# First queries and keys in two token halves, modulation columns by transposes, moved pieces, banks and picks, and a last tile of two halves, in a two-layer transformer with modulated norms on eight cores

## Chip, cores and metric

One Trainium2 chip, 8 cores, one program on all of them. The time is the device time of the slowest core in microseconds (us). Engines as in the profile: PE is TensorE, PEld its weight loads, DVE VectorE, ACT ScalarE, POOL GpSimd, SP SyncE, which only issues DMAs here.

## What is computed

Two layers over x (4 samples, 512 tokens, 512 features), each with a modulation from a small vector c, an attention, and a mixture of low-rank experts:

```python
mod = (silu(c) @ wmod).reshape(4, 6, 1, 512)       # sa, ca, ga, sb, cb, gb
ga, gb = sign(g) * maximum(abs(g), 0.25)           # for both gates
h = layernorm(x) * (1 + ca) + sa
x = x + ga * attention(h)
h = layernorm(x) * (1 + cb) + sb
x = x + gb * ffn(h)
```

Attention of layer 0 has 8 heads of width 8; that of layer 1 has 32 query and 8 key heads of width 16 and is causal. The ffn is `h @ W + b` plus 8 experts of rank 16, weighted in layer 0 by a router and in layer 1 by a softmax over products of per-expert queries and keys.

## The kernel before

A pair of cores takes one sample: each makes keys and values of all 512 tokens, and from layer 1 on only its own 256 tokens' queries and outputs. Tokens go in tiles of 128 (TT = 4 of all, UT = 2 of the own), features in chunks of 128 (CH = 4). SyncE loads the weights in one long list of DMAs.

The work of every engine is an order written out by hand. The eight PSUM banks are named X0 to X2, K0 to K2, T and A. `job_table` (line 85) lists every use of a bank, a job, in the order of use, with the number of its reads; `free`, `filled` and `drained` turn that into waits on two semaphores a bank.

Start. Four token tiles are normalised and turned (`turned0`); products with the identity (`keep_clock`, line 1180) fill in on TensorE, and modulation sums of pair 0 come between. ScalarE copies the sums to `raw`, `first_columns` turns them into columns (TensorE at line 1171, ScalarE at line 635), and hT is scaled. `qk0` (line 1307) makes the queries and keys of layer 0 in one bank, ScalarE takes the high part (line 687), VectorE the low part (line 930), and TensorE stacks both (lines 1208 and 1211), with a block of values (line 1314) between.

The attention of layer 0 runs over 32 units, one head and one tile of keys each. A unit on TensorE is a key-major score product (`e0`, line 1266; ScalarE takes the exponential at line 712), query-major products that run ahead (`x0`, line 1248; VectorE takes their maxima at line 955), every fourth unit products with the values (line 1285), and what `BETWEEN0` names: `pm`, a piece of modulation pair 1, which holds the gate of layer 0's attention and ffn; `mx`, the maxima turned (line 1256) and then copied by ScalarE; `ms`, a whole modulation sum (line 1158); `pk`, output strips turned (line 1295). `ROWS_OUT0` says behind which unit's exponential ScalarE issues a modulation row to DRAM (line 371), from where SyncE broadcasts it to all partitions (line 380).

The gates go through `pm` (TensorE), `mod_rows` (ScalarE, line 627), `bounded_gates` (GpSimd, lines 512 to 518), `rows_out` (ScalarE) and `rows_to_all` (SyncE); then GpSimd makes, in this order, the gated output weights (line 522), four gated chunks of the base weights, their split in high and low parts (lines 529, 532), the gated wB, the gated bias (line 525), the split of A (lines 552, 554), and `deviation(1, 0)` (lines 496, 498): the inverse deviation of the first token tile of the next norm, from VectorE's statistics (lines 846, 848).

Behind the attention TensorE makes the output products (`projected0`, line 1379), the turned tiles of the next norm (`turned`, line 1204), the base products of the ffn (`base_high0`, `base_low0`, lines 1394, 1395, 1400), the experts (lines 1407 to 1411), the turned expert weights (`weighted_turned`, line 1447) and their low-rank products (`low_rank0`, line 1454).

The attention of layer 1 runs over 48 units likewise: `key_major1` (lines 1572, 1574; exponential at line 813), `query_major1` (line 1553; maxima at line 1090), values (line 1592), strips turned (line 1601), and `BETWEEN1`: `q` queries (line 1502), `sk` and `sq` stacks, `mx` maxima turned (line 1561), `tr` outputs turned (line 1610). `DIVIDED1` says behind which query-major score VectorE divides a key head's output by its sums (lines 975, 977).

The last tile, token tile 1 of the last ffn, is summed in one bank, `y3.1`; VectorE adds it to the residual in two halves (line 1140) and SyncE stores each (line 468).

## Time and profile before

| | us |
|---|---|
| median of 3 runs | 201.06 (200.07 to 201.09) |
| the profiled execution, its own time | 201.28 |
| its span, slowest core (7) | 199.4 |

| engine | busy us | share |
|---|---|---|
| PE | 182.0 | 91% |
| PEld | 124.9 | 63% |
| DVE | 114.2 | 57% |
| ACT | 94.7 | 47% |
| POOL | 78.7 | 39% |

A row of a timeline has the start in us from the span's start, the duration in us, engine, line, operation, output <- input by the program's names, shape, and the number of instructions merged; in brackets how long the engine was idle before and what ended that. SPq and ACTq are DMA issues of SyncE and ScalarE. Times are those of core 7 where no other core is named.

### The profile page before, as it was taken

The page shows a single profiled execution, that of the slowest core. Times are in us where ns is not written, and L with a number is a line of the kernel's source. Part 1 is how long each engine was busy: PE and PEld are TensorE (multiplying, and loading weights), DVE is VectorE, ACT ScalarE, POOL GpSimd, SP SyncE. Part 2 cuts the span into 40 slices and gives each one's busy share as a digit, 9 for nine tenths or more (in the row PEclk, how much of TensorE's full clock was granted, in tenths as well). Part 3 has the DMA queues.
Part 4 walks back from the last instruction along what each step waited for, and adds up shares of the span by engine and source line. Part 5 has one row for each costly group of instructions (what it writes and reads, how often), then busy time and mean ns, then how long its engine had stood idle before and what let it go on. Part 6 is the DMA issues. An engine that isn't in the chain of part 4 may idle for free. (4 is left out here: it accounts for less than half of the span.)

```text
span 199.4 us, 3754 instructions; the slowest of 8 cores (197.1 to 199.4 us)
## 1 busy us (share of the span) xinstructions
PE 182.0 (91%) x1378; PEld 124.9 (63%) x1378; DVE 114.2 (57%) x344; ACT 94.7 (47%) x184; POOL 78.7 (39%) x110
## 2 busy tenths in 40 slices
PE   3788999989989989999999899979999989999993
PEld 3646577455544358976598587657666666458871
DVE  0723179795840787589961794866774731155342
ACT  4914187646787243210213664846884767212210
POOL 7520000240699936204420000703999990316000
PEclk9996999999999999999999999999999999999999
DMA  6999699405999993591159400029300300000002
GB/s 146 267 290 324 212 288 322 137 12 120 329 330 209 194 232 124 121 260 40 56 109 274 148 0 0 3 58 217 99 0 2 91 17 3 0 0 3 0 0 105
DMA packets 13907, 25.64 MB, mean 129 GB/s; under 512 B 2029, under 2 KB 5121, under 8 KB 13890
## 3 DMA queue, kind: packets, MB, share of 16 engines
q1 hardware_dynamic: 13578, 25.39, 45.6%
q8 instruction: 11, 0.18, 0.4%
q10 hardware_dynamic: 312, 0.02, 0.1%
q14 instruction: 6, 0.05, 0.1%
HBM read 24.34 MB, written 0.54 MB: 125 GB/s over the span
## 5 line engine op out<-in xcount | busy, mean ns | idle before, releaser
L813 ACT ACTIVATE PR<-K 128x512 f32<-128x512 f32 (+2 forms) x48 | 23.5, 530 | 9.8 <-PE K L1574 9.5
L955 DVE TENSOR_REDUCE mpad<-X 128x1 f32<-128x512 f32 x32 | 20.3, 685 | 4.6 <-PE X L1248 4.5
L1090 DVE CUSTOM_DVE_ANT_0 war<-X,maskq 128x512 f32<-128x512 f32 (+3 forms) x32 | 15.0, 487 | 10.1 <-PE X L1553 10.1
L712 ACT ACTIVATE PR<-K 128x512 f32<-128x512 f32 x32 | 17.7, 601 | 6.3 <-PE K L1266 5.7
L1553 PE MATMUL X<-KS,QS 96*128 96x512 f32 (+2 forms) x48 | 19.2, 426 | 0.5 <-ACT KS L663 0.4
L1572 PE MATMUL K<-QS,KS 128*128 128x512 f32 (+2 forms) x48 | 19.2, 413 | 0.0
L1090 DVE CUSTOM_DVE_ANT_0 wqk<-X,maskq 128x512 f32<-128x512 f32 (+3 forms) x32 | 15.0, 489 | 3.4 <-PE X L1553 3.3
L1266 PE MATMUL K<-QS,KS 128*128 128x512 f32 x32 | 13.2, 442 | 0.6 <-ACT PR L712 0.6
L522 POOL TENSOR_TENSOR wbase<-wbase,gate 128x512 f32<-128x512 f32 x8 | 10.0, 1281 | 8.4 <-DMA gate<-mod_rows 8.4
L658 ACT ACTIVATE QS<-T 32x512 fp32r<-32x512 f32 (+1 forms) x17 | 10.1, 592 | 6.2 <-PE T L1561 3.6
L1248 PE MATMUL X<-KS,QS 96*128 96x512 f32 x32 | 12.2, 411 | 0.1
L1574 PE MATMUL K<-maskk,identb 128*128 128x128 bf16 (+1 forms) x48 | 11.9, 247 | 0.0
L1180 PE MATMUL K<-ident 128*128 128x128 f32 x44 | 8.7, 366 | 3.4 <-POOL mpad L486 3.4
L512 POOL TENSOR_SCALAR otok<-raw 128x256 f32<-128x256 f32 x1 | 1.1, 1097 | 27.2 <-ACT raw L627 27.2
L1180 PEld LDWEIGHTS K<-ident 128*128 128x128 f32 x44 | 7.9, 270 | 4.7 <-POOL mpad L486 3.4
L1592 PE MATMUL A<-PR,vals 128*32 128x256 f32 (+3 forms) x256 | 10.4, 302 | 0.5 <-ACT PR L813 0.3
L512 POOL TENSOR_SCALAR hT<-wv 128x256 f32<-128x256 f32 x1 | 1.1, 1082 | 23.2 <-PE A L1502 23.2
L1572 PEld LDWEIGHTS K<-QS,KS 128*128 128x128 f32 x48 | 9.1, 190 | 1.6 <-issue 0.6
L1592 PEld LDWEIGHTS A<-PR,vals 128*32 128x32 f32 x256 | 7.4, 109 | 4.3 <-DVE otok L977 1.7
L563 POOL TENSOR_TENSOR x<-x,gbias 128x512 f32<-128x512 f32 x4 | 5.2, 1290 | 12.4 <-DVE oT L1030 8.6
L532 POOL TENSOR_TENSOR w_lo<-wbase,w_hi 128x512 fp32r<-128x512 f32 x8 | 10.0, 1280 | 0.0
L1553 PEld LDWEIGHTS X<-KS,QS 96*128 96x128 f32 x48 | 8.9, 197 | 1.6 <-DVE mpad L1090 1.0
(286 smaller groups left out, 434.1 us busy)
## 6 DMA issues: line engine op xcount, KB each, us to landing
wmod<-in_wmod SPq DMA_DIRECT2D x10, 1024.0 KB, 10.9
wmod<-in_wmod SPq DMA_DIRECT2D x4, 512.0 KB, 8.8
wmod<-mod_rows SPq DMA_DIRECT2D x3, 512.0 KB, 5.7
x<-in_x SPq DMA_DIRECT2D x4, 256.0 KB, 3.8
wbase<-in_wbase SPq DMA_DIRECT2D x1, 1024.0 KB, 14.4
gate<-mod_rows SPq DMA_DIRECT2D x2, 512.0 KB, 6.4
wq<-in_wq SPq DMA_DIRECT2D x1, 1024.0 KB, 14.1
wo<-in_wo SPq DMA_DIRECT2D x4, 256.0 KB, 13.5
```

Source lines behind the costliest of these rows:

```text
L658: act.activation(dst, src, ACT.Copy).then_inc(drain(job), 1)
L712: act.activation(pr_slots[:, u % PR_SLOTS, :], bank(f"e0.{u}")[:, :], ACT.Exp).then_inc(drain(f"e0.{u}"), 1)
L813: act.activation(PR[:, kh % 2, o:o + w], bank(f"e1.{u}")[:, 0:w], ACT.Exp, scale=HD1 ** -0.5)\
L955: dve.tensor_reduce(maxima_of(s % 2, 0)[:, qt, k:k + 1], bank(job)[:, :], AX.X, ALU.max).then_inc(drain(job), 1)
L1090: dve.tensor_tensor_reduce(out=junk[n % 2][:, o:o + w], in0=bank(job)[:, o:o + w], in1=maskq[:, N - w:N], scale=1.0, scalar=-BIG, op0=ALU. ...
L1180: pe.matmul(bank(job)[:, 0:P], ident[:, :], ident[:, :], start=True, stop=True)
L1248: pe.matmul(bank(job)[:, :], QS0[0:STACK, h // 2, qt * P:(qt + 1) * P], KS[0:STACK, h, :], start=True, stop=True).then_inc(fill(job), 1)
L1266: pe.matmul(bank(job)[:, :], KS[:, h, kt * P:(kt + 1) * P], QS0[:, h // 2, :], start=True, stop=True)\
L1553: pe.matmul(bank(job)[:, 0:len(ks) * w].rearrange("p (k n) -> p k n", k=len(ks)), QS[0:STACK, g, pr, tq, :], KS[0:STACK, 2 * g + ks[0]:2 * ...
L1572: pe.matmul(dst, KS[:, kh, kt * P:(kt + 1) * P], QS[:, g, pr:pr + n_pr, kt:TT, :], start=True, stop=False)
L1574: pe.matmul(dst[:, :, 0, :], identb[:, :], maskk[:, None, :].to_broadcast([P, n_pr, 2 * OWN]), start=False, stop=True).then_inc(fill(job), 1)
L1592: mm = pe.matmul(dst, vals[:, at:at + STRIP], own, start=(kt == 0), stop=(kt == TT - 1))
```

## The change

1. `first_columns`: two 128x128 transposes replace two matmuls with a 4-column operand; ScalarE reads every 32nd column of the result.
2. `qk0` becomes `qk0.0` and `qk0.1`, 256 tokens each, in banks K1 and K2, with a copy by ScalarE and a difference by VectorE each; the values `v0` move from K2 to K1, the `keep_clock` products stay in K2.
3. `pm`: four pieces of one chunk behind units 3, 4, 5 and 6 (the last behind that unit's `mx`) in place of two of two chunks behind units 3 and 4. ScalarE copies the sum behind unit 6. `ROWS_OUT0` goes from units 8 and 10 to 10 and 11, the first `pk` from 23 to 25.
4. From score 24 (layer 0) and 36 (layer 1) on the key-major scores use X0 as a fourth bank.
5. `BETWEEN1`: most `sk`, `sq` and `mx` steps a unit later, some `q` pieces earlier. `DIVIDED1`: two scores earlier.
6. ffn of layer 0: `base_low0(2)` ahead of `weighted_turned(0)`, and `low_rank0(0)` between the halves of `base_high0(3)`.
7. The last tile as two halves of 256 columns in banks K0 and K2 (`y3.1`, `y3.2`), each added and stored by itself.

```diff
--- before.py
+++ after.py
@@ -72,14 +72,19 @@
-BETWEEN0 = [(3, "pm", 1, 0), (4, "pm", 1, 1), (6, "mx", 2), (9, "ms", 2),
-            (14, "mx", 3), (22, "mx", 4), (23, "pk", 0)]
-ROWS_OUT0 = {8: 1, 10: 2}
+BETWEEN0 = [(3, "pm", 1, 0), (4, "pm", 1, 1), (5, "pm", 1, 2), (6, "mx", 2), (6, "pm", 1, 3), (9, "ms", 2),
+            (14, "mx", 3), (22, "mx", 4), (25, "pk", 0)]
+ROWS_OUT0 = {10: 1, 11: 2}
 UNITS1 = KV * len(KM1)
-BETWEEN1 = [(0, "q", 2, 0), (1, "mx", 0, 1), (1, "q", 2, 1), (2, "q", 3, 0), (3, "q", 3, 1), (4, "sk", 1, 2), (6, "sq", 2, 0), (8, "mx", 1, 0),
-            (10, "mx", 1, 1), (12, "sq", 2, 1), (14, "sk", 1, 3), (16, "sq", 3, 0), (18, "mx", 2, 0), (20, "sq", 3, 1), (22, "mx", 2, 1),
-            (25, "ms", 5), (28, "tr", 0), (30, "mx", 3, 0), (34, "mx", 3, 1), (38, "tr", 1), (45, "tr", 2)]
+BETWEEN1 = [(0, "q", 2, 0), (1, "q", 2, 1), (1, "mx", 0, 1), (1, "q", 3, 0), (2, "q", 3, 1), (5, "sk", 1, 2), (7, "sq", 2, 0), (9, "mx", 1, 0),
+            (11, "mx", 1, 1), (13, "sq", 2, 1), (15, "sk", 1, 3), (17, "sq", 3, 0), (19, "mx", 2, 0), (21, "sq", 3, 1), (23, "mx", 2, 1),
+            (25, "ms", 5), (28, "tr", 0), (31, "mx", 3, 0), (34, "mx", 3, 1), (38, "tr", 1), (45, "tr", 2)]
+def score_bank(n, alone):
+    return f"K{n % 3}" if n < alone else ("K0", "K1", "K2", "X0")[(n - alone) % 4]
...
@@ -94,11 +99,12 @@
         add(f"t0.{c}", bank)
-    add("qk0", "K1", 2), add("v0", "K2")
+    add("qk0.0", "K1", 2), add("qk0.1", "K2", 2), add("v0", "K1")
     add("sq0.0", "T", 2), add("sk0.0", "A", 4), add("sk0.1", "K0", 4), add("sq0.1", "A", 2), add("ms1", "A")
         add(f"x0.{n}", f"X{n % 3}")
-        add(f"e0.{n}", f"K{n % 3}")
+    for n in range(STEPS * 2 * TT):
+        add(f"e0.{n}", score_bank(n, 24))
     add("mx0.0", "T"), add("mx0.1", "T")
...
@@ -125,7 +131,8 @@
         add(f"x1.{n}", f"X{(n + 1) % 3}", len(QM1[n % len(QM1)][2]))
-        add(f"e1.{n}", f"K{n % 3}")
+    for n in range(UNITS1):
+        add(f"e1.{n}", score_bank(n, 36))
     add("mx1.0.0", "T")
...
@@ -142,7 +149,7 @@
     add("ar1", "X2"), add("s0", "T", 2), add("s1", "X0", 2)
-    add("y3.0", "X1"), add("y3.1", "K0", 2), add("w3", "K1")
+    add("y3.0", "X1"), add("y3.1", "K0"), add("y3.2", "K2"), add("w3", "K1")
     return table
...
@@ -157,7 +164,7 @@
-DIVIDED1 = [n for n in (ahead1(6 * kh + 10) for kh in range(KV)) if n < STEPS * len(QM1)]
+DIVIDED1 = [n - 2 for n in (ahead1(6 * kh + 10) for kh in range(KV)) if n < STEPS * len(QM1)]
...
@@ -462,9 +469,8 @@
             for u in range(UT):
-                parts = column_parts(u)
-                for i, part in enumerate(parts):
-                    drained(sp, f"y3.{u}", len(parts) - 1 - i)
+                for i, part in enumerate(column_parts(u)):
+                    drained(sp, f"y3.{u + i}")
                     sp.dma_start(t["out"][u * P:(u + 1) * P, part], xq[:, u, part]).then_inc(ld["out"], 16)
...
@@ -630,7 +636,7 @@
                 filled(act, "mc0")
-                made = bank("mc0")[:, 0:2 * CH].rearrange("p (m k h) -> p m k h", k=2, h=2)
+                made = bank("mc0")[:, 0:2 * P].rearrange("p (m k h z) -> p m k h z", m=2, k=2, h=2)[:, :, :, :, 0]
                 for k in range(2):
...
@@ -683,8 +689,10 @@
                 modulated(c)
-            filled(act, "qk0")
-            act.activation(part_hi, bank("qk0")[:, :], ACT.Identity, bias=bqk).then_inc(drain("qk0"), 1)
+            for h in range(2):
+                filled(act, f"qk0.{h}")
+                act.activation(part_hi[:, h * HALF:(h + 1) * HALF], bank(f"qk0.{h}")[:, 0:HALF], ACT.Identity, bias=bqk)\
+                    .then_inc(drain(f"qk0.{h}"), 1)
             filled(act, "sk0.0")
...
@@ -716,7 +724,7 @@
                 between(BETWEEN0, u, {"ms": mod_rows, "mx": maxima0, "pk": lambda g: None,
-                                      "pm": lambda n, part: mod_rows(n) if part else None})
+                                      "pm": lambda n, part: mod_rows(n) if part == CH - 1 else None})
                 if u in ROWS_OUT0:
...
@@ -925,10 +933,12 @@
                     .then_inc(drain(f"t0.{c}"), 1)
-            filled(dve, "qk0")
-            drained(dve, "qk0", 1)
-            dve.scalar_tensor_tensor(out=part_lo, in0=bank("qk0")[:, :], scalar=bqk, in1=part_hi.bitcast(F32),
-                                     op0=ALU.add, op1=ALU.subtract).then_inc(drain("qk0"), 1)
+            for h in range(2):
+                at = slice(h * HALF, (h + 1) * HALF)
+                filled(dve, f"qk0.{h}")
+                drained(dve, f"qk0.{h}", 1)
+                dve.scalar_tensor_tensor(out=part_lo[:, at], in0=bank(f"qk0.{h}")[:, 0:HALF], scalar=bqk, in1=part_hi[:, at].bitcast(F32),
+                                         op0=ALU.add, op1=ALU.subtract).then_inc(drain(f"qk0.{h}"), 1)
             filled(dve, "sq0.0")
...
@@ -1135,9 +1145,11 @@
                 dve.wait_ge(s_xb, TT + u + 1)
-                filled(dve, f"y3.{u}")
-                for part in column_parts(u):
-                    dve.tensor_tensor(xq[:, u, part], xq[:, u, part], bank(f"y3.{u}")[:, part], ALU.add).then_inc(drain(f"y3.{u}"), 1)
+                for i, part in enumerate(column_parts(u)):
+                    job = f"y3.{u + i}"
+                    filled(dve, job)
+                    dve.tensor_tensor(xq[:, u, part], xq[:, u, part], bank(job)[:, 0:part.stop - part.start], ALU.add)\
+                        .then_inc(drain(job), 1)
...
@@ -1168,8 +1180,7 @@
                 for m in range(2):
-                    mm = pe.matmul(bank("mc0")[:, m * 4:(m + 1) * 4], modraw[0][:, m * P:(m + 1) * P],
-                                   ident[:, :].rearrange("p (j z) -> p j z", z=STRIP)[:, :, 0], start=True, stop=True)
+                    mm = pe.transpose(bank("mc0")[:, m * P:(m + 1) * P], modraw[0][:, m * P:(m + 1) * P], ident[:, :])
                 mm.then_inc(fill("mc0"), 1)
...
@@ -1296,16 +1307,18 @@
             pe.wait_ge(s_init, 10)
-            keep_clock("v0", 12)
+            keep_clock("qk0.1", 12)
             turned0()
             first_columns()
-            keep_clock("v0", 5)
+            keep_clock("qk0.1", 5)
             pe.wait_ge(ld["wqk0"], 16)
-            free(pe, "qk0")
-            for c in range(CH):
-                drained(pe, f"t0.{c}")
-                mm = pe.matmul(bank("qk0")[:, :], wqk0[:, c, :], hT[:, c, :], start=(c == 0), stop=(c == CH - 1))
-            mm.then_inc(fill("qk0"), 1)
+            for h in range(2):
+                free(pe, f"qk0.{h}")
+                for c in range(CH):
+                    drained(pe, f"t0.{c}")
+                    mm = pe.matmul(bank(f"qk0.{h}")[:, 0:HALF], wqk0[:, c, :], hT[:, c, h * HALF:(h + 1) * HALF],
+                                   start=(c == 0), stop=(c == CH - 1))
+                mm.then_inc(fill(f"qk0.{h}"), 1)
             def value_block0(kt):
...
@@ -1321,11 +1334,11 @@
             first = [("sq0.0", Q_HI, Q_LO, 0), ("sk0.0", K_HI, K_LO, H0 * HD0)]
-            drained(pe, "qk0", 1)
+            drained(pe, "qk0.1", 1)
             for job, at_hi, _, rows in first:
                 stack_high(bank(job)[0:STACK, :], at_hi, rows, part_hi)
-            drained(pe, "qk0")
+            drained(pe, "qk0.1")
             for job, _, at_lo, rows in first:
...
@@ -1352,7 +1365,7 @@
                 between(BETWEEN0, u, {"ms": mod_sums, "mx": maxima_turned0,
-                                      "pm": lambda n, part: mod_sum(n, (2 * part, 2 * part + 1)),
+                                      "pm": lambda n, part: mod_sum(n, (part,)),
                                       "pk": strips_turned0})
...
@@ -1469,10 +1482,11 @@
             experts0(3)
+            base_low0(2)
             weighted_turned(0)
-            base_low0(2)
+            base_high0(3, (0, 1))
             low_rank0(0)
-            base_high0(3, (0, 1, 2, 3))
+            base_high0(3, (2, 3))
             base_low0(3)
...
@@ -1682,19 +1696,31 @@
             wide_low(bank("y3.0")[:, :], token_tile(0), h3L, w_hi, False)
+            last = [(bank(f"y3.{1 + i}")[:, 0:HALF], part) for i, part in enumerate(column_parts(1))]
+            def last_high(cs):
+                for c in cs:
+                    for w in (w_hi, w_lo):
+                        for dst, part in last:
+                            pe.matmul(dst, h3R[:, c, token_tile(1)], w[:, c, part], start=(c == 0 and w is w_hi), stop=False)
             free(pe, "y3.1")
-            wide_high(bank("y3.1")[:, :], token_tile(1), h3R, w_hi, w_lo, (0, 1))
+            free(pe, "y3.2")
+            last_high((0, 1))
             free(pe, "w3")
             mm.then_inc(fill("w3"), 1)
-            wide_high(bank("y3.1")[:, :], token_tile(1), h3R, w_hi, w_lo, (2, 3))
+            last_high((2, 3))
             pe.wait_ge(s_wg, 2 * (CH + 1))
             pe.matmul(bank("y3.0")[:, :], hwT[:, 0, :], wB[:, :], start=False, stop=True).then_inc(fill("y3.0"), 1)
-            pe.matmul(bank("y3.1")[:, :], hwT[:, 1, :], wB[:, :], start=False, stop=False)
-            wide_low(bank("y3.1")[:, :], token_tile(1), h3L, w_hi, True).then_inc(fill("y3.1"), 1)
+            for i, (dst, part) in enumerate(last):
+                pe.matmul(dst, hwT[:, 1, :], wB[:, part], start=False, stop=False)
+                for c in range(CH):
+                    mm = pe.matmul(dst, h3L[:, c, token_tile(1)], w_hi[:, c, part], start=False, stop=(c == CH - 1))
+                mm.then_inc(fill(f"y3.{1 + i}"), 1)
```

## Rows read from the trace of the kernel before

**Rows 1.** Each core's span and mean granted TensorE clock

```profile
core 1: 197.1 us, clock 1.000
...
core 7: 199.4 us, clock 0.991
```

**Rows 2.** Timeline of the start, core 7: TensorE, ScalarE and VectorE

```profile
9.16 0.55 PE L1193 MATMUL X<-ident,PR 128*128 128x128 f32 x3 [1.30 <-ACT PR L680]
...
16.38 0.61 PE L1171 MATMUL T<-ident,raw 128*128 128x4 f32 x4 [0.50 <-ACT raw L623]
...
23.32 0.69 ACT L687 ACTIVATE hTR<-K,consts 128x512 fp32r<-128x512 f32 x1 [4.49 <-PE K L1307]
...
24.13 0.75 DVE L930 SCALAR_TENSOR_TENSOR hTL<-K,consts,hTR 128x512 fp32r<-128x512 f32 x1 [5.21 <-ACT hTR L687]
...
24.93 0.48 PE L1211 MATMUL T<-hTL,pick 128*96 128x512 f32 x1 [0.17 <-DVE hTL L930]
```

**Rows 3.** Timeline of units 3 to 10 of the first attention

```profile
38.15 0.38 ACT L627 ACTIVATE raw<-A 128x256 f32<-128x256 f32 x1 [0.91 <-PE A L1158]
...
40.64 0.66 PE L1256 MATMUL T<-ident,mpad 128*128 128x128 f32 x4 [0.60 <-DVE mpad L906]
...
43.48 0.91 ACTq L371 DMA_DIRECT2D mod_rows<-raw  x1
...
46.58 0.49 ACTq L371 DMA_DIRECT2D mod_rows<-wv  x1
```

**Rows 4.** Timeline of GpSimd from the gate on, and of SyncE's broadcast

```profile
38.62 1.10 POOL L512 TENSOR_SCALAR otok<-raw 128x256 f32<-128x256 f32 x1 [27.20 <-ACT raw L627]
...
41.78 0.73 POOL L518 TENSOR_TENSOR raw<-raw,otok 128x256 f32<-128x256 f32 x1
...
45.13 0.33 SPq L380 DMA_DIRECT2D gate<-mod_rows  x1
...
51.48 1.29 POOL L522 TENSOR_TENSOR wo<-wo,gate 65x512 f32<-65x512 f32 x1 [8.97 <-DMA gate<-mod_rows]
...
69.56 0.18 POOL L496 TENSOR_TENSOR vareps<-mv,epscol 128x1 f32<-128x1 f32 x1
```

**Rows 5.** Timeline of GpSimd on core 1, the same deviation

```profile
67.17 0.19 POOL L496 TENSOR_TENSOR vareps<-mv,epscol 128x1 f32<-128x1 f32 x1 [1.44 <-DVE mv L848]
```

**Rows 6.** Timeline, core 7, around the first turned tile of the next norm

```profile
68.90 0.18 DVE L848 BATCH_NORM_AGGREGATE mv<-st 128x2 f32<-128x6 f32 x1
...
69.76 1.10 PE L1379 MATMUL K<-wo,oT 65*128 65x512 f32 x2
...
71.38 0.63 PE L1204 MATMUL T<-ident,PR 128*128 128x128 f32 x4 [0.52 <-DVE PR L882]
```

**Rows 7.** Timeline of TensorE on core 0, at its start

```profile
10.17 0.55 PE L1193 MATMUL X<-ident,PR 128*128 128x128 f32 x3 [2.03 <-ACT PR L680]
```

**Rows 8.** Windows of core 0: stretch, its length, busy us (instructions), PEclk, DMA, GB/s

```profile
10.50:11.00 0.50, 0.50 (x8) 0.23 (x9) 0.00 (x0) 0.50 (x2) 0.42 (x2) 0.59 1.09 336
...
13.50:14.00 0.50, 0.50 (x9) 0.15 (x8) 0.00 (x0) 0.00 (x0) 0.00 (x0) 0.50 0.86 283
```

**Rows 9.** Windows of core 7, the same columns

```profile
16.40:19.10 2.70, 2.70 (x14) 2.70 (x15) 1.53 (x2) 1.77 (x4) 0.00 (x0) 0.58 1.00 342
```

**Rows 10.** Waits of TensorE, core 7: us in total, times, longest

```profile
PE T L1561 <- DVE mpad L906: 1.7, 3, 1.0
...
PE K L1266 <- ACT PR L712: 0.6, 2, 0.3
...
PE X L1553 <- ACT KS L663: 0.4, 1, 0.4
...
PE T L1447 <- DVE oT L1030: 0.3, 1, 0.3
```

**Rows 11.** Timeline of the end, core 7: 256-wide products, and the last adds

```profile
188.95 1.60 PE L1681 MATMUL X<-QS,KS 128*128 128x256 f32 x12
...
196.35 0.75 DVE L1140 TENSOR_TENSOR xq<-xq,K 128x256 f32<-128x256 f32 x2 [1.10 <-PE K L1400]
```

More of the change, by code:

```diff
@@ L1183, in turned0 @@
                 for q in range(TT):
-                    keep_clock("v0", (0, 1, 1, 0)[q])
+                    keep_clock("qk0.1", (0, 1, 1, 0)[q])
                     if q < XN0:
```

## The prediction

> **What bounds the kernel now.** I read the spans by core first. The slowest core, 7, takes 199.4 us at a mean granted clock of 0.991, core 1 takes 197.1 us at 1.000 [rows 1], so part of the time lies in a clock loss that some cores have. The busy shares come next: TensorE is by far the busiest engine, and the chain that ended last consists almost wholly of its matmuls. So a step counts only if it shortens TensorE's work, removes one of its waits, or makes a new one. The timelines of the four places that the change touches (the start, units 3 to 12 of the first attention, the two reordered stretches behind it, the last tile) show who comes last there. For the moved modulation pieces I followed GpSimd's timeline from the gate to the first normalisation of the second layer part, since that is where their result goes.
>
> **The start: columns and halves.** The columns of the modulation now take two transposes in place of two matmuls with 4 columns each. Before they were four instructions in 0.61 us; three 128x128 transposes took 0.55 us at 9.16 us [rows 2], so I take 0.4 for two. ScalarE waits for them, and TensorE's next products are queued behind them, so 0.2 us is gained either way. ScalarE's reads become strided, 8 values either way: I cost that at nothing, between 0 and 0.1 us.
> The halves: eight 512-wide products became sixteen 256-wide ones, the same columns, so the same time. What is gained is behind the last one: ScalarE's copy (0.69 us) and VectorE's difference (0.75 us, in series) have half the width for the second half, about 0.4 and 0.4 us, since the first halves run beside the second products. TensorE waited for that difference at 24.93 us [rows 2]. With halves it comes by some 23.3 + 0.4 + 0.4 = 24.2 us, before TensorE is through the value block and two high stacks; these then follow each other at 0.24 us, and the low stacks start at about 24.5 instead of 24.93. With the wait before the high ones (some 0.1 us) that is 0.5 us. The value block now shares a bank with the first half and waits for that half's two readers; they end a microsecond before the second half's products do, so that wait is free (if not, up to 0.4 us). Sum of the start: 0.7 us, bounds 0.3 to 0.9.
>
> **Units 3 to 10 of the first attention: the moved pieces.** The gate's modulation sum was made in two double pieces behind units 3 and 4; now it comes in four single ones behind units 3, 4, 5 and 6, the last behind the turned maxima of unit 6. TensorE's own balance is about nil: the first double piece filled a wait for ScalarE's copy, the later ones move into the 0.60 us wait for VectorE at 40.64 us [rows 3], and each extra piece costs some 0.1 to 0.2 us of switching. But their result is late. ScalarE copied it at 38.15 us [rows 3]. The difference of unit 5's scores gives back 0.5 us, so the maxima are turned at about 40.1, the last piece runs at 40.5 to 41.2, and ScalarE, which copies the maxima first, reads the sum at about 41.4: 3.3 us later. GpSimd's four gate steps took from 38.62 to 42.51 us [rows 4], now from about 41.9 to 45.8.
> The row's way out moves with it. ScalarE issued it behind unit 8, at 43.48 us; now it stands behind unit 10, where the other row's issue stood before, at 46.58 us [rows 3]: 3.1 us later, and the gates are there by then. Queued behind it on ScalarE is only unit 11's exponential. SyncE's broadcast of the gate came 1.65 us after the issue, at 45.13 us, and GpSimd's first use of it at 51.48 us [rows 4]; behind that broadcast on SyncE stand a weight pair, two weights and the second row, none needed before this attention ends.
> From 51.48 us GpSimd works without a pause (gated weights, splits, biases) until it makes the first deviation of the next layer norm at 69.56 us [rows 4]: 18.08 us of work that the change leaves alone. On core 7 the statistics for it had ended at 68.90 + 0.18 = 69.08 us [rows 6], so GpSimd was already last by 0.4 us. On core 1 it had waited 1.44 us [rows 5]. So this chain has no slack on the slow cores and 1.4 us at best. Shifted by 3.1 - 0.7 = 2.4 us it puts the deviation at 72.0 and TensorE's first turned tile, which was at 71.38 [rows 6], at 73.8 us. This is the term with most weight: +2.4 us on the slow cores, about +1 on core 1. Bounds: 1.0 (the gate lands as quickly as its share of traffic allows) to 2.9 us (a start that gains only 0.2).
> It also hides every gain ahead of it: the 0.7 us at the start (already taken off the 3.1), and the fourth score bank and the later picks in the last units of this attention, worth at most the 0.6 us that TensorE waited there for ScalarE [rows 10].
> TensorE is then idle from the end of the third projection, 69.76 + 1.10 us less 1.2 us of gains, that is 69.7, to 73.8 us: 4 us. On core 0 an idle of 2.03 us before 10.17 us was followed by a granted clock of 0.59 and then 0.50 until past 13.50 us [rows 7, 8]. That is 1.2 in place of 2.4 GHz for some 3.4 us, at the cost of half, 1.7 us. On core 7 idle times of no more than a microsecond, close together ahead of 16.4 us, had the same end: 0.58 over the next 2.7 us [rows 9]. A single idle of 1.30 us at 9.16 us [rows 2] had not. The matmuls behind the turned tile are dense, so I take +1.7 us; bounds 0 and 2.5.
>
> **The reordered first mixture.** The low products of tile 2 stand ahead of the turned weights, so TensorE no longer waits 0.3 us there [rows 10]; the products of tile 3 between hide ScalarE's copy. The first tile's result comes some 0.6 us later, but VectorE is then still with the second router. Gain 0.3 us, bounds 0 and 0.5.
>
> **The second attention.** TensorE waited three times for VectorE's maxima, 1.7 us in all, the longest 1.0, and 0.4 us for key stacks [rows 10]. One piece of queries now stands ahead of the first of these maxima (all of its 0.4 us is covered), and units 8 to 23's steps come a unit later, which puts one score pair and one query product, some 0.6 us, ahead of the longest. The divisions come two scores earlier on VectorE; from the second on they may wait for their turned strips and so hold VectorE's next maximum, at no cost while TensorE's rows, not VectorE's, are dense. The fourth bank from unit 36 on can save what is left of short waits for ScalarE, some 0.2 us. Gain 1.0 us, bounds -0.3 and 1.8.
>
> **The last tile.** Its products are halved in width, not in number of columns. Twelve 256-wide ones took 1.60 us elsewhere [rows 11], 0.12 us each at their spacing, so 24 halves cost what 12 whole ones cost, within 0.1 us. The first half is added and sent while the second is computed, so behind the last product stands one add (0.42 us) in place of two (0.75 us in all), and the last store no longer queues behind the first [rows 11]. Gain 0.4 us, bounds 0.2 and 0.5.
>
> **Sum.** Against the profiled 201.28 us: +2.4 + 1.7 - 0.3 - 1.0 - 0.4 = +2.4, or 203.7 us. The median of the runs is 201.06, 0.2 below, so the forecast is 203.5 us, with 201.8 to 204.6 as its own range.
>
> **Rivals.**
> First: the gate's delay is hidden, and the gains land. The broadcast's wait would have to shrink by over 2.4 us, for which the spread among cores speaks a little (core 1's GpSimd had 1.44 us to spare [rows 5]); then all gains count: 0.7 + 0.3 + 0.3 + 1.0 + 0.4 = 2.7 us (0.3 for the banks), or 198.4 us, and 199.5 if half a microsecond to one of delay remains. Against it speaks that GpSimd's 18.08 us have no pause.
> The Trainium skill speaks for this rival: its page "DMA: Bandwidth & Descriptors", section "Anatomy of one DMA — SWDGE (gpsimd) path", puts a transfer that GpSimd issues at about 2.0 us plus its bytes at 436 GB/s. By it the gate's half megabyte would take 3.2 us, an estimate, and the delay would be gone. The trace disagrees for this one, which SyncE issues: 6.35 us from its issue to its use [rows 4].
> Second: the delay counts but the clock holds: 203.5 - 1.7 = 201.8 us, within 0.5% of before. For it: the idle of 1.30 us that did not lower the clock [rows 2]. Against it: 2.03 us did [rows 7], and this one is twice that.
> Third, slower yet: the low clock, once there, lasts for two such stretches, because TensorE keeps waiting for VectorE behind its first tiles. That costs 1.7 us more from the point where TensorE's idle before the second turned tile exceeds a microsecond: 205.2 us. Against it: TensorE had only one wait for VectorE in that whole stretch, the 0.3 us at the turned weights [rows 10].
> Fourth: the second attention's moves turn into new waits and give nothing: +1.0, 204.5 us.
>
> **How the numbers follow.** The forecast has 0.45, the first rival 0.26, the second 0.17, the third and fourth together 0.12. A difference under 0.5% (1.0 us) can't be told from none. Faster than 200.05: 0.28. Within: 0.16, most of the second rival. Slower than 202.07: 0.56. The range has to reach into the first rival: 199.0 to 204.6 leaves out its lower part and the slowest cases, 2 in 10.
>
> **What would show it.** Right: the broadcast of the gate some 2.4 us later on SyncE, GpSimd's first deviation near 72 us with no wait ahead of it, a TensorE idle of about 4 us ahead of the turned tile, a clock below 1.00 near 72 to 78 us; no wait for the low part at 24.9; one wait of 1.0 us less in the second attention; one add behind the last product. Wrong: a GpSimd that waits for statistics at that deviation on the slow cores, which means that the chain had slack I did not see; or a clock of 1.00 throughout.

## The result and the profile after

The changed kernel took 206.36 us (median of four runs, 205.27 to 206.98) beside 201.07 us for the kernel before. The ratio is 1.0261, interval 1.0196 to 1.0325. The forecast was 203.5 us with 199.0 to 204.6: the sign was right, the size was not. The profiled execution took 205.97 us, 4.7 more than the 201.28 of before.

The spans by core of the kernel after; they answer to [rows 1].

```profile
core 0: 199.5 us, clock 0.991
...
core 5: 204.2 us, clock 0.975
```

All eight are slower than core 1 was before (197.1), and the clock is below 1.00 on every one. The slowest is now core 5. Its start and the second unit of the first attention, from the timelines of TensorE and VectorE (start, duration, engine, line, operation, tiles, and in brackets the idle time before it with its releaser):

```profile
16.28 0.44 PE L1183 MATMUL T<-ident,raw 128*128 128x128 f32 x2 [0.51 <-ACT raw L629]
...
22.90 0.45 PE L1222 MATMUL T<-hTL,pick 128*96 128x512 f32 x1
...
24.36 0.74 PE L1259 MATMUL X<-KS,QS 96*128 96x512 f32 x2
...
31.82 0.50 PE L1277 MATMUL K<-QS,KS 128*128 128x512 f32 x1 [1.27 <-DVE vals L970]
```

```profile
31.34 0.42 DVE L970 TENSOR_TENSOR vals<-K,bv 128x256 f32<-128x256 f32 x1 [1.27 <-DMA wo<-in_wo]
```

The low stacks follow without a wait, as forecast [rows 2]. The last two rows were not forecast: VectorE waits for a DMA, and TensorE's second score product waits for VectorE. Then the gate's chain, on GpSimd, SyncE's queue, and TensorE at the turned tile; these answer to [rows 4] and [rows 6].

```profile
42.07 1.10 POOL L518 TENSOR_SCALAR otok<-raw 128x256 f32<-128x256 f32 x1 [29.75 <-ACT raw L633]
...
45.24 0.73 POOL L524 TENSOR_TENSOR raw<-raw,otok 128x256 f32<-128x256 f32 x1
54.85 1.28 POOL L528 TENSOR_TENSOR wo<-wo,gate 65x512 f32<-65x512 f32 x1 [8.88 <-DMA gate<-mod_rows]
...
72.87 0.19 POOL L502 TENSOR_TENSOR vareps<-mv,epscol 128x1 f32<-128x1 f32 x1
```

```profile
48.64 0.33 SPq L387 DMA_DIRECT2D gate<-mod_rows  x1
```

```profile
69.41 1.10 PE L1392 MATMUL K<-wo,oT 65*128 65x512 f32 x2
74.70 0.66 PE L1215 MATMUL T<-ident,PR 128*128 128x128 f32 x2 [4.19 <-DVE PR L890]
```

From the first gated weight to the deviation GpSimd takes 72.87 - 54.85 = 18.02 us (18.08 before), without a pause, and TensorE is idle for 4.19 us. Windows of core 5 behind that (stretch, its length, busy time of PE, PEld, DVE, ACT, POOL with their instructions, granted clock, DMA share, GB/s):

```profile
72.00:74.00 2.00, 0.00 (x0) 0.00 (x0) 0.20 (x1) 0.00 (x0) 1.62 (x3) 0.84 1.03 198
74.00:76.00 2.00, 1.30 (x5) 1.25 (x6) 1.93 (x4) 0.18 (x1) 0.47 (x2) 0.50 1.04 309
76.00:78.00 2.00, 2.00 (x4) 0.91 (x3) 1.72 (x4) 0.90 (x2) 0.40 (x2) 0.50 0.73 269
78.00:80.00 2.00, 2.00 (x6) 1.52 (x6) 1.34 (x3) 0.00 (x0) 1.86 (x3) 0.50 0.54 215
80.00:82.00 2.00, 2.00 (x18) 1.85 (x16) 1.02 (x2) 0.90 (x2) 1.13 (x1) 0.96 0.00 0
```

The granted clock is 0.50, the 1.2 GHz level, from 74 to 80 us while TensorE is busy all the time from 76 us on. Its 512-wide base products start 0.43 us apart from 78 to 80 us (78.14 and 78.57 are two of them); at a clock of 1.00 they start 0.23 us apart. I had put the whole stretch at 3.4 us.

To compare kernels whose cores start at different moments I cut each core's time at the first turned tile (line 1204 before, 1215 after) and at the first scores of the second attention (line 1553 before, 1567 after). On core 1 of before, with clock 1.000, they stand at 69.09 and 109.98 us of 197.1: 40.89 us for the middle, 87.1 for the rest, 128.0 from the turned tile to the end. On core 5 of after they are at 74.70 and 118.31 of 204.2: 43.61, 85.9 and 129.5 us.

### The profile page after: what moved, and what is told of

It is laid out like the page before. It is cut to its first block and busy times, and to the rows that moved or that the text cites. A ratio compares the mean times of both kernels' runs of the same rounds, so it can differ in the third digit from the quotient of the medians.

```text
span 204.2 us, 3798 instructions; the slowest of 8 cores (199.5 to 204.2 us)
## 1 busy us (share of the span) xinstructions
PE 184.6 (90%) x1398; PEld 129.3 (63%) x1398; DVE 115.0 (56%) x345; ACT 94.3 (46%) x185; POOL 78.6 (38%) x110
## 5 line engine op out<-in xcount | busy, mean ns | idle before, releaser
L821 ACT ACTIVATE PR<-K 128x512 f32<-128x512 f32 (+2 forms) x45 | 22.3, 536 | 4.2 <-PE K L1588 3.9
L720 ACT ACTIVATE PR<-K 128x512 f32<-128x512 f32 x30 | 16.7, 599 | 9.1 <-PE K L1277 8.6
L1586 PE MATMUL K<-QS,KS 128*128 128x512 f32 (+2 forms) x45 | 17.7, 407 | 0.0
L1588 PE MATMUL K<-maskk,identb 128*128 128x128 bf16 (+1 forms) x45 | 11.1, 247 | 0.0
L890 DVE SCALAR_TENSOR_TENSOR PR<-PR,rstd,wmod 128x512 f32<-128x512 f32 x10 | 7.5, 748 | 4.9 <-POOL rstd L504 4.9
L1277 PEld LDWEIGHTS K<-QS,KS 128*128 128x128 f32 x30 | 5.6, 193 | 7.3 <-issue 4.2
```

Of the source, the lines that this page charges most:

```text
L720: act.activation(pr_slots[:, u % PR_SLOTS, :], bank(f"e0.{u}")[:, :], ACT.Exp).then_inc(drain(f"e0.{u}"), 1)
L821: act.activation(PR[:, kh % 2, o:o + w], bank(f"e1.{u}")[:, 0:w], ACT.Exp, scale=HD1 ** -0.5)\
L1277: pe.matmul(bank(job)[:, :], KS[:, h, kt * P:(kt + 1) * P], QS0[:, h // 2, :], start=True, stop=True)\
L1586: pe.matmul(dst, KS[:, kh, kt * P:(kt + 1) * P], QS[:, g, pr:pr + n_pr, kt:TT, :], start=True, stop=False)
L1588: pe.matmul(dst[:, :, 0, :], identb[:, :], maskk[:, None, :].to_broadcast([P, n_pr, 2 * OWN]), start=False, stop=True).then_inc(fill(job), 1)
```

## The experiments

Each ratio is to the kernel before as it ran beside that experiment, where its median was 201.1 to 201.9 us; so ratios can be compared between experiments, and microseconds only roughly.

**The gate's part undone.** The changed kernel with the pieces and rows where they had been (parts of the lines, and with them the two lines that make and copy the pieces):

```diff
-... (4, "pm", 1, 1), (5, "pm", 1, 2), (6, "mx", 2), (6, "pm", 1, 3), ...
-ROWS_OUT0 = {10: 1, 11: 2}
+... (4, "pm", 1, 1), (6, "mx", 2), ...
+ROWS_OUT0 = {8: 1, 10: 2}
```

**Expected.** 

> The changed kernel with one part undone: the pieces of the gates' modulation sum and the issue of both modulation rows stand behind the units of the kernel before (two double pieces behind units 3 and 4, rows behind units 8 and 10). Theory (the late gate makes GpSimd late, TensorE idle for 2.4 to 4.2 us ahead of the first turned tile, and that idle lowers its clock): the idle falls below 1 us, the clock behind it stays at 1.00, the gain of all other parts is left, 197.5 to 200 us. Rival (the loss lies in the other parts, the value bank's wait and the second attention): still 203 us or more.

**Measured.** 201.4 us, ratio 1.0011 (0.9973 to 1.005). So this part is what made the kernel slower by 2.5%. But I had expected 197.5 to 200 us, and the gain of the other parts does not show in the time. On core 5 the turned tile came at 68.48 us, with 0.29 us of idle, and clock 1.000; from there to the end it took 195.5 - 68.48 = 127.0 us. Seven cores were at 195.4 to 197.7 us, but core 4, which waited 2.70 us for the weight and then ran at a low clock, took 199.7. Two of its rows:

```profile
32.62 0.42 DVE L970 TENSOR_TENSOR vals<-K,bv 128x256 f32<-128x256 f32 x1 [2.70 <-DMA wo<-in_wo]
```

```profile
34.00:36.00 2.00, 2.00 (x8) 1.56 (x7) 1.56 (x4) 1.86 (x4) 0.00 (x0) 0.50 0.92 293
```

**The gate's part alone, and its row alone.** The first of these puts the diff above the other way round into the kernel before, the second only `ROWS_OUT0`.

**Expected, both lines.** 

> The kernel before with this part alone of the change: four single pieces behind units 3 to 6, rows behind units 10 and 11. Theory: the gate's broadcast is issued some 3 us later, TensorE idles 3 to 4 us ahead of the first turned tile, half clock for 3.4 or 6.8 us behind it, 205 to 207.5 us. Rival: 201 to 202 us, as the pieces only fill waits.

**Expected, the row alone.** 

> The kernel before with only the issue of the two modulation rows moved, from behind units 8 and 10 to behind 10 and 11; the pieces stay. Theory: what counts is when the row leaves, so this alone gives nearly all the delay (3.1 us at the broadcast), 204.5 to 207 us. Rival (what counts is when the sum is made): the broadcast follows the sum, less than 1 us of delay, 201 to 202 us.

**Measured.** 208.19 us, ratio 1.0326 (1.0261 to 1.0391), and 207.56 us, 1.0297 (1.0234 to 1.036), each 0.6 to 0.7 us beyond its range. The second shows which half of the edit it is. GpSimd, SyncE's queue and TensorE of its core 5:

```profile
41.48 0.73 POOL L518 TENSOR_TENSOR raw<-raw,otok 128x256 f32<-128x256 f32 x1
54.48 1.28 POOL L522 TENSOR_TENSOR wo<-wo,gate 65x512 f32<-65x512 f32 x1 [12.26 <-DMA gate<-mod_rows]
```

```profile
47.92 0.33 SPq L380 DMA_DIRECT2D gate<-mod_rows  x1
```

```profile
74.33 1.09 PE L1204 MATMUL T<-ident,PR 128*128 128x128 f32 x4 [3.78 <-DVE PR L882]
```

The gates are made by 42.2 us (42.5 on core 7 before), and the broadcast is still issued at 47.92 instead of 45.23 (core 5 of before). The cores start at different moments, so I also count from each core's first scores of the first attention (line 1248 before, 1259 after). From there the broadcast was issued after 18.7 us on every core before, after 21.8 with the row alone (seven cores; the eighth waited for the weight), and after 22.1 on every core with both. So the row's place on ScalarE makes 3.1 us of the delay, as forecast, and the four pieces 0.3. Here 18.0 us of GpSimd follow too.

**The clock held.** The changed kernel with products of the identity with itself, whose results nobody reads, in TensorE's idle time:

```diff
+            keep_clock("h1.0", 16)
             turned(1, 0)
```

**Expected.** 

> The changed kernel with 16 products of the identity with itself (32 instructions, 3.4 us at full clock) ahead of the first turned tile, where TensorE idles; their result is not used. Theory (idle lowers the clock, and that costs 1.7 to 3.4 us besides the 3 us of delay): the clock stays at 1.00 behind that tile, the deviation on GpSimd is as late as in the changed kernel, and the time falls by 2 to 3.5 us to 203 to 204 us. Rival (the clock is lowered by something else, or its loss is hidden behind VectorE): 205.5 to 207 us.

**Measured.** 204.35 us, ratio 1.0154 (1.0094 to 1.0214), 0.35 us above the range that I had expected. On core 5:

```profile
68.36 3.74 PE L1191 MATMUL T<-ident 128*128 128x128 f32 x32
72.75 0.63 PE L1215 MATMUL T<-ident,PR 128*128 128x128 f32 x4 [0.66 <-DVE PR L890]
```

```profile
72.00:74.00 2.00, 1.34 (x7) 0.69 (x6) 1.93 (x4) 0.58 (x1) 0.41 (x2) 1.00 0.97 224
74.00:76.00 2.00, 2.00 (x9) 1.56 (x9) 2.00 (x4) 0.61 (x2) 0.78 (x2) 1.00 0.88 325
```

The clock stays at 1.00, and from the turned tile to the end it takes 199.8 - 72.75 = 127.05 us, where the changed kernel took 129.5; over the eight cores it is 126.9 to 127.6 against 128.5 to 130.0. So the low clock was worth 2.5 us on the slowest core, not 1.7. The turned tile itself stays late: 71.6 to 76.65 us, where the changed kernel had 70.7 to 74.7. The latest, core 6, had waited 2.21 us for the weight.

**The bias on its own semaphore.** In the changed kernel VectorE waits for the values' bias alone:

```diff
-            row_to_all(bv[:, :], t["bv0"], ld["wo0"])
+            row_to_all(bv[:, :], t["bv0"], ld["bv"])
...
-            gp.wait_ge(ld["wo0"], 16 * 6)
+            gp.wait_ge(ld["wo0"], 16 * 5)
...
-                    dve.wait_ge(ld["wo0"], 16 * 6)
+                    dve.wait_ge(ld["bv"], 16)
```

**Expected.** 

> The changed kernel with that one semaphore: VectorE waits for the values' bias alone, not for the attention weight behind it in the same queue. My theory: the wait of 0.5 to 2.7 us on VectorE and on TensorE's second score product goes, so that no core's gate broadcast comes later than 47.5 us (48.6 on the slowest core of the changed kernel), and the ratio falls from 1.026 to 1.015 to 1.022. Rival: it is only the spread among cores that made the slowest one; then the ratio stays at 1.026.

**Measured.** 205.14 us, ratio 1.0198 (1.0161 to 1.0236). No core has the wait, seven of eight broadcasts are issued between 46.2 and 46.8 us, and one, whose columns came late at 17.44 us, at 47.68. The ratio is in the range of my theory, but its interval overlaps that of the changed kernel, so the time alone does not show a gain. The trace decides what the wait was for: the weight behind the bias, not the bias. What stays is the delay and the clock. The slowest core, 4, has its turned tile at 72.91 us and takes 202.8 - 72.91 = 129.9 us from there.

**The start alone.** The kernel before with the transposes, the halves and the values in bank K1.

**Expected.** 

> The kernel before with the start alone changed: columns by transposes, queries and keys in halves in two banks, the values in the first half's bank. My prediction: low stacks follow the high ones without a wait, 0.5 to 0.7 us earlier, and that reaches the end: ratio 0.9965. My theory now: the same at the stacks, but the values' bank K1 is wanted by the second score product, a unit earlier than K2 was, and VectorE frees it only when the attention weight has landed; on several cores the wait of 0.5 to 2.7 us eats the gain: ratio 0.998 to 1.004.

**Measured.** 201.05 us, ratio 0.9986 (0.9961 to 1.0012). From the columns to the first scores it is 24.39 - 16.31 = 8.08 us on core 1, where before it was 24.38 - 15.66 = 8.72: 0.64 us gained, and the same on the others within 0.1 us, but for two cores of before with a low clock there, which took 10.04. But five of eight cores wait for the weight (0.26 to 1.50 us), as core 4 does:

```profile
31.54 0.42 DVE L964 TENSOR_TENSOR vals<-K,bv 128x256 f32<-128x256 f32 x1 [1.50 <-DMA wo<-in_wo]
```

The wait does not account for all that is missing: in this execution the span runs on for 2.5 to 2.9 us behind the last add, where before it was 2.3 to 2.4. Why stays open.

**The mixture's order alone.**

**Expected.** 

> The kernel before with the first mixture's order alone changed. My prediction: 0.3 us gained (the wait of the turned weights goes). My theory now: TensorE is through 0.5 us earlier, but ScalarE's copy of the turned weights, and behind it the second router's exponential, come later, VectorE's chain of additions and norms is the last there and starts 0.3 to 0.4 us later, and the value block waits 0.9 us for it; from the turned tile to the first scores of the second attention 41.2 us instead of 40.9: ratio 1.001 to 1.002.

**Measured.** 201.51 us, ratio 1.0013 (0.9984 to 1.0042), which can't be told from none; the trace can. Its core 1, first VectorE, then TensorE:

```profile
86.58 0.18 DVE L1014 TENSOR_REDUCE lsum<-lg 128x2 f32<-128x30 f32 x1 [0.96 <-ACT lg L741]
...
89.06 0.68 DVE L852 TENSOR_TENSOR x<-x,X 128x512 f32<-128x512 f32 x1
```

```profile
93.07 0.60 PE L1204 MATMUL T<-ident,PR 128*128 128x128 f32 x4
...
95.19 1.02 PE L1512 MATMUL K<-wv,hT 128*128 128x128 f32 x7 [0.95 <-DVE x L852]
```

And the same operations on core 1 of the kernel before:

```profile
86.12 0.18 DVE L1014 TENSOR_REDUCE lsum<-lg 128x2 f32<-128x30 f32 x1 [0.53 <-ACT lg L741]
...
88.61 0.68 DVE L852 TENSOR_TENSOR x<-x,X 128x512 f32<-128x512 f32 x1
```

```profile
93.55 0.60 PE L1204 MATMUL T<-ident,PR 128*128 128x128 f32 x4
...
94.88 1.13 PE L1511 MATMUL K<-wv,hT 128*128 128x128 f32 x8 [0.17 <-ACT hT L658]
```

The first turned tiles were at 69.12 and 69.09 us, so these times compare directly. TensorE reaches the next turned tile 0.48 us earlier, but ScalarE copies the turned weights later, the second router's exponential stands behind that copy, and VectorE, which then works without a pause, starts its first addition 0.45 us later. The value block waits for VectorE to empty its bank and comes 0.31 us later. From the first turned tile to the first scores of the second attention it is 41.14 to 41.20 us on the eight cores, where before it was 40.84 to 40.89. Forecast: 0.3 us gained.

**The second attention alone, the last tile alone.**

**Expected, attention.** 

> The kernel before with the second attention's part alone: the moved queries, picks and steps, the divisions two scores earlier and the fourth score bank from unit 36. My prediction: 1.0 us gained (bounds -0.3 and 1.8), the three waits for the maxima of 1.7 us become one or none, ratio 0.995. My theory now, from the stretch from the first scores of that attention to the end, which took 87.1 us before and 85.9 with this part and the last tile together: 0.8 to 0.9 us, ratio 0.995 to 0.997. Rival: the gain of 1.2 us is the last tile's; then this one is at 1.000.

**Expected, last tile.** 

> The kernel before with the last tile in two half-width banks alone. My prediction: 0.4 us gained, one add and one store behind the last product instead of two, TensorE's time the same within 0.1 us, ratio 0.998 (0.9975 to 0.9995). Rival: the halves cost TensorE more than 0.3 us, since each product loads its weights again for half the columns; then 1.000 or above.

**Measured.** 200.17 us, ratio 0.9957 (0.9928 to 0.9986), and 200.58 us, 0.9982 (0.9946 to 1.0018). From the first scores of that attention to the end, cores with a clock of 1.000 took 196.6 - 110.58 = 86.0 us and 197.0 - 110.30 = 86.7, where before it was 87.1: gains of 1.1 and 0.4 us (together, in the changed kernel, 1.2). Up to the last add the two together gain 1.5 us, 84.8 to 83.3; behind it the changed kernel's span runs on for 2.6 us in place of 2.3. The ratio of the last tile alone can't be told from none. The waits of the first, and the end of the second on VectorE, which answer to [rows 10] and [rows 11]:

```profile
PE X L1559 <- DVE mpad L1096: 0.5, 2, 0.3
...
PE X L1559 <- ACT KS L669: 0.4, 1, 0.4
...
PE T L1567 <- DVE mpad L912: 0.2, 1, 0.2
```

```profile
193.55 0.42 DVE L1140 TENSOR_TENSOR xq<-xq,K 128x256 f32<-128x256 f32 x1 [0.21 <-PE K L1709]
194.39 0.42 DVE L1140 TENSOR_TENSOR xq<-xq,K 128x256 f32<-128x256 f32 x1 [0.41 <-PE K L1709]
```

Of the 1.7 us for the turned maxima 0.2 are left; the query-major scores wait 0.5 us for VectorE, where it was 0.2, so 0.3 have moved there.

**GpSimd's split behind the deviation.** In the changed kernel:

```diff
-            gp.wait_ge(s_pad, 1)
-            split_a(0, war[:, :, :])
-            gp.wait_ge(s_bg, 1)
...
             deviation(1, 0)
+            gp.wait_ge(s_pad, 1)
+            split_a(0, war[:, :, :])
+            gp.wait_ge(s_bg, 1)
             deviation(1, 1)
```

**Expected.** 

> The changed kernel with GpSimd's 2.1 us of splitting the low-rank weights moved from ahead of the next layer norm's first deviation to behind it. My theory: GpSimd's 18.1 us from the gate's landing to that deviation have no slack, so they become 16.0 us, TensorE's idle ahead of the turned tile falls from about 4 to about 2 us on most cores, and with it a part of the low clock goes; ratio to before 1.005 to 1.013 instead of 1.026. Rival: TensorE waits for something else there (VectorE's normalisation, the banks), or the split is wanted as soon as the deviation; then the idle stays over 3 us and the ratio over 1.02.

**Measured.** 203.84 us, ratio 1.0196 (1.0128 to 1.0263), well above the 1.005 to 1.013 that I expected. Its interval overlaps that of the changed kernel, so the gain shows in the trace of some cores, not surely in the time. The cores fall into two groups; core 2, then core 5:

```profile
68.76 0.63 PE L1215 MATMUL T<-ident,PR 128*128 128x128 f32 x4 [0.70 <-DVE PR L890]
```

```profile
70.67 1.09 PE L1215 MATMUL T<-ident,PR 128*128 128x128 f32 x4 [2.55 <-DVE PR L890]
```

Both had issued the broadcast at 46.2 us, so the rest is how long it takes to land. The three cores with an idle of 0.70 to 0.90 us kept a clock of 0.998 or more and took 195.8 to 196.5 us; the five with 1.98 to 2.57 us lost clock and took 198.6 to 200.7. The slowest core sets the time, so it is the second group that counts.

**A version that beats both.** It combines what gains with cures for what costs: the gate's rows and pieces as before, the mixture as before, the bias on its own semaphore; and in a second step GpSimd's split behind the deviation.

**Expected, without the split's move.** 

> The changed kernel with the gate's pieces and rows where they were before, with the first mixture in its old order, and with the values' bias counted by a semaphore of its own, so that VectorE no longer waits for the whole attention weight. My theory: three parts of the change cost time (gate rows, mixture order, the bias's wait behind the shared K1 bank), the others give about 0.6 us at the start and 1.3 us behind the mixture. Then the first turned tile comes near 68.5 us on most cores, no core has a wait for the values at the score product of unit 1, from the turned tile to the end it takes 126.7 us instead of 128.0, and the ratio to before is 0.982 to 0.992. Rival: the bias itself lands as late as the weights; then a wait of 0.5 us or more stays on several cores and the ratio is 0.993 to 1.0.

**Expected, with it.** 

> The same move of GpSimd's split in the version that has the gate's rows, the mixture's order as before and the bias on a semaphore of its own. My theory: there GpSimd is last by 0.8 us at the first deviation, since the earlier start and the fourth score bank have made TensorE and VectorE earlier but not the gate's chain; the idle of 0.8 to 1.0 us ahead of the turned tile falls to 0.1 to 0.3 and the ratio to before from 0.994 to 0.986 to 0.991. Rival: the split is then late for the experts' products, or the second deviation comes late behind it; the time stays within 0.3% of the version without the move.

**Measured.** 200.42 us, ratio 0.994 (0.9909 to 0.997), and with the split's move 197.96 us, 0.9871 (0.9825 to 0.9916). The first was expected at 0.982 to 0.992: all its parts stand in the trace as they should, but GpSimd is last by 0.75 to 1.08 us at the turned tile, and its runs scatter from 197.6 to 201.0 us. The profiled execution is the fastest of the twelve, with a clock of 0.997 or more on every core; in each of the others at least one core had a mean clock of 0.980 to 0.991, and the slowest core took 197.2 to 199.3 us. No trace shows where those lost it. With the move GpSimd is no longer last, it waits 0.7 to 1.6 us for VectorE's statistics, and the runs scatter less, from 197.2 to 199.75. Core 1:

```profile
68.30 0.63 PE L1215 MATMUL T<-ident,PR 128*128 128x128 f32 x4 [0.43 <-DVE PR L890]
```

All eight cores are between 194.6 and 195.4 us, with clocks of 0.994 or more. From the turned tile to the end it takes 195.0 - 68.30 = 126.7 us.

## Why the prediction was wrong

Its mechanism held, and its sizes did not. The gate's row is issued later, GpSimd's 18 us behind its landing have no slack, TensorE idles ahead of the turned tile, and the clock falls. Undoing that part removes the loss, adding its row alone makes it. The step that failed most plainly is the price of the clock: one stretch at the low level, where seven of eight cores had two. By the steps of the prediction:

- **The start, 0.7 us.** The gain is there, 0.64 us, up to the first scores. What failed behind it is the step on the value block's bank. I asked when the block may begin in K1 and found that free. I did not ask who wants K1 next. It is the second score product, a unit earlier than K2's user, and VectorE may empty the bank only when the attention weight has landed, since the bias shares that weight's semaphore. Waits of 0.45 to 2.70 us followed, on three cores of the changed kernel and six with the gate's part undone. On core 5 a low clock followed the wait of 1.27 us: 0.60 in the window from 32 to 34 us and 0.55 from 34 to 36, where core 0, without a wait, had 1.00. It need not: core 4 of the kernel with the start alone waited 1.50 us and kept 1.00. But this wait alone does not explain the miss. Without it (the bias on its own semaphore) the ratio is 1.0198, or 205.05 us of 201.07, still outside the forecast's range.
- **The gate's delay, +2.4 us.** The mechanism came, a little dearer: counted from the first scores, 3.4 us at the broadcast (18.7 to 22.1) in place of 3.1, or 2.8 once the gain of the start is taken off. On the fastest core I had put it at about 1 us; the earliest turned tile of all cores went from 69.09 to 70.71, 1.6 us. The slowest cores differ by more, 74.70 - 71.38 = 3.3 us at the turned tile, beyond my bound of 2.9. But they had different starts. Core 7 of before had lost 1.3 us to a low clock ahead of its first scores [rows 9] (10.04 us from the columns, where six cores took 8.7), so they stood late:

```profile
26.42 0.74 PE L1248 MATMUL X<-KS,QS 96*128 96x512 f32 x2
```

Core 5 of after kept its clock there and was at 24.36, 2.1 us earlier. From there to the broadcast it took 48.64 - 24.36 = 24.3 us against 18.7: 3.4 for the row and the pieces, and 2.1 for the wait of 1.27 us and the low clock behind it. The sum is -2.1 + 3.4 + 2.1 - 0.1 (a quicker landing) = 3.3. My sum had neither the lost clock that a core may get rid of, nor the wait. That the pieces make the gates late is true and adds 0.3 us; the row's place on ScalarE is the rest.

- **The clock, +1.7 us.** Mis-sized: 2.5 us on core 5, by the run with the clock held. One stretch costs about 1.5 us (core 0 of after: 199.5 - 71.04 = 128.5 us to the end, against 127.0 with full clock), and that is what I had. But seven of the eight cores stayed at the low level for longer, 3.0 us dearer on core 7 (202.2 - 72.18 = 130.0). With the clock held the ratio is 1.0154, or 204.2 us of 201.07, inside the forecast's range. So, by the medians, this term alone decides between outside and inside.
- **The first mixture, -0.3 us.** The sign was wrong, +0.3 us. I named VectorE's second router as cover for a later first tile. VectorE was no cover but the bound, and the edit delayed it through ScalarE's queue.
- **The second attention and the last tile, -1.0 and -0.4 us.** Right: 1.1 and 0.4 alone; 1.2 together, since 0.3 were lost behind the last add.

So the slowest core is 4.8 us longer: 3.3 at the turned tile, 2.5 of clock and 0.3 of mixture, less 1.2 behind, or 4.9. The forecast had 2.4, 1.7, -0.3 and -1.4, or 2.4. Of the 2.5 us between them 0.9 are the delay, 0.8 the clock, 0.6 the mixture and 0.2 the rest.

Of the rivals, the second (the clock holds, 201.8 us) fell with the windows. The first, a hidden delay, fell with GpSimd's row: the gate took 54.85 - 48.64 = 6.2 us from issue to use. For a transfer that GpSimd issues the Trainium skill ("DMA: Bandwidth & Descriptors", section "Anatomy of one DMA — SWDGE (gpsimd) path") gives about 2.0 us plus the bytes at 436 GB/s, by estimate 3.2 us. This transfer came from SyncE's queue and took twice that, as it had before, so the figure did not carry over to it; no run here has the gate sent by GpSimd. The third, with two stretches of low clock and 205.2 us, is nearly what came, and I gave it and the fourth together 0.12. The reason that I gave for it did not come: between 76 and 80 us TensorE waited for nobody. Why the low level lasts longer stays open; what I should have weighed is that an idle of 4 us is twice the one that I priced it by.

## What to carry to other kernels

When a tile moves to another bank, look at both ends: who must empty the old one, and who wants it next, down to the semaphore on which the emptying engine waits. Where a row leaves on one engine's queue, its place in that queue is its time, and a chain without a pause behind it, 18 us here, carries every microsecond to its end; look there for work that can stand behind the wanted result. An idle time of TensorE that passes one or two microseconds, by the table below, is to be priced with the clock behind it, and for the slowest of the cores.

## What the runs showed that I had not expected

I set the idle time ahead of the first turned tile beside the granted clock of the stretch from 70 to 82 us, for all cores of the fourteen kernels profiled:

| idle ahead of the turned tile | cores | clock 1.00 | about 0.86 | 0.72 to 0.76 |
|---|---|---|---|---|
| up to 1.08 us | 75 | 75 | 0 | 0 |
| 1.71 to 2.95 us | 15 | 0 | 10 | 5 |
| 3.12 us and more | 22 | 0 | 3 | 19 |

No core lies between. An idle of up to 1.08 us cost nothing at this place, and one of 1.71 us or more always did; 0.86 is one stretch at the 1.2 GHz level, which cost 1.5 to 1.7 us up to the first scores of the second attention, and 0.72 is two, which cost 1.8 to 3.2 us. The prediction had an idle of 4 us and took the price of one stretch; by this table two were likelier. What decides among cores with the same idle stays open: with GpSimd's split moved, 2.57 us cost one stretch (core 7, 114.83 - 72.22 = 42.6 us for the middle) and 2.55 us two (core 5, 43.95), where full clock takes 41.1. The table counts profiled executions alone, and eight of its 75 cores are those of the run whose idle time was filled with products.

The same broadcast of 512 KB, issued at 46.2 us on both cores, let TensorE go on at 68.76 us on one and at 70.67 on the other. A spread of 2 us between cores in landing times is as large as most of the gains here, and the slowest core takes the worst of it.
